# A two-layer transformer stack on one core: loads in pieces, queries blanked by ScalarE, smaller chunks of maxima, sums of the rotated keys on GpSimd, and another order of the steps

**Profile.** How to read it: one execution, slowest core, us unless ns; L and a number is a source line. 1 busy time by engine, 2 the same in 40 slices (tenths; PEclk the granted TensorE clock), 3 DMA queues, 4 the chain that set the end, 5 groups by cost and what they waited for, 6 DMA issues and landing times.

```text
span 364.9 us, 5099 instructions
## 1 busy us (share of the span) xinstructions
PE 314.7 (86%) x1880; PEld 139.6 (38%) x1880; DVE 267.6 (73%) x693; ACT 158.9 (44%) x180; POOL 51.4 (14%) x40
## 2 busy tenths in 40 slices
PE   7817999999998997588778888989999999999990
PEld 2404334577775572233112212322223244354630
...
GB/s 203 270 289 56 14 25 2 56 1 2 1 2 115 5 12 0 89 0 55 133 0 2 7 1 2 100 81 2 195 2 0 9 1 2 0 0 2 30 0 29
DMA packets 13448, 16.35 MB, mean 45 GB/s; under 512 B 3568, under 2 KB 12016, under 8 KB 13040
## 3 DMA queue, kind: packets, MB, share of 16 engines
...
## 4 chain that ended last, share of the span: by engine, by line
PE 42%; DVE 26%; issue 17%; DMA 5%; POOL 4%; ACT 3%; SPq 1%; POOLq 0%; DVEq 0%; ACTq 0%
PE pairs_ps L557 28%; DVE mx L1044 7%; PE out_ps L557 6%; PE misc_ps L557 4%; DVE mx L1048 3%; DMA qT<-qpl 3%; DMA qT<-mpl 3%; POOL pT L520 3%; DVE ACC L1214 2%; ACT pT L851 2%; DVE turned L932 1%; DVE XN L960 1%; POOL rstd L492 1%; DVE rest L932 1%; DVE ACC L932 1%
## 5 line engine op out<-in xcount | busy, mean ns | idle before, releaser
L851 ACT ACTIVATE pT<-pairs_ps 128x1024 f32<-128x1024 f32 (+1 forms) x96 | 94.4, 1022 | 84.3 <-PE pairs_ps L557 83.5
L1044 DVE TENSOR_REDUCE mx<-pairs_ps 128x2 f32<-128x1024 f32 x64 | 74.3, 1216 | 0.6 <-PE pairs_ps L557 0.3
L557 PE MATMUL pairs_ps<-experts,hid 128*128 128x128 f32 (+1 forms) x352 | 62.2, 334 | 0.1
L492 POOL TENSOR_TENSOR rstd<-var,consts 128x4 f32<-128x4 f32 x14 | 14.6, 1044 | 263.9 <-DVE var L952 134.9
L557 PEld LDWEIGHTS pairs_ps<-experts,hid 128*128 128x128 f32 x352 | 44.9, 192 | 16.0 <-issue 16.0
L557 PE MATMUL misc_ps<-ones,zeros 128*128 128x512 bf16 x138 | 43.2, 427 | 3.2 <-POOL ones L544 2.5
L557 PE MATMUL pairs_ps<-XT,experts 128*128 128x512 f32 x96 | 45.3, 614 | 0.6 <-DVE mx L1048 0.5
L557 PE MATMUL out_ps<-pT,V 128*32 128x512 f32 x256 | 33.3, 603 | 0.0
L1048 DVE TENSOR_REDUCE mx<-pairs_ps 128x8 f32<-128x616 f32 x32 | 23.7, 793 | 12.3 <-PE pairs_ps L557 12.3
L520 POOL TENSOR_SCALAR pT<-pT 77x1024 f32<-77x1024 f32 x8 | 24.9, 3126 | 38.0 <-ACT pT L851 38.0
L1214 DVE SCALAR_TENSOR_TENSOR X<-pairs_ps,gw,X 128x128 f32<-128x128 f32 x64 | 18.0, 344 | 16.0 <-PE pairs_ps L557 15.8
...
## 6 DMA issues: line engine op xcount, KB each, us to landing
qT<-qpl SPq DMA_DIRECT2D x36, 128.0 KB, 2.5
...
kT<-kpl SPq DMA_DIRECT2D x12, 128.0 KB, 2.5
...
qT<-zeros SPq DMA_DIRECT2D x6, 128.0 KB, 6.3
...
```

Of the source, the lines that this page charges most:

```text
L492: return pool.tensor_tensor(out, a, c, op)
L557: return nc.tensor.matmul(out, lhsT, rhs, start=start, stop=stop)
L851: nc.scalar.activation(pT[n % PT_BUFS][0:rows_, 2 * (p % 2):2 * (p % 2) + 2, :], pair_ps(step)[0:rows_, :, :], ACT.Exp, scale=SCALE[layer] ...
L1044: V_.tensor_reduce(mx[k][:, t, :, p % n], ps[:, :, :], AX.X, ALU.max).then_inc(pairs.read_sem(step), 1)
```

**Old kernel.**

- median of 3 runs: 365.19 us (364.46 to 366.49)
- the profiled execution: 366.7 us
- its span, first to last instruction: 364.9 us
- mean granted clock of TensorE: 0.944
- busy: TensorE, VectorE, ScalarE, GpSimd: 314.7, 267.6, 158.9, 51.4 us
- DMA: 16.35 MB

**Computes.**

```python
x = x + xattn0(layernorm(x), ctx, ctx)     # 16 heads of 8 features, 77 context keys, softmax
x = x + ffn0(layernorm(x))                 # 8 experts, hidden 256, relu squared, the best 2 per token, softmax weights
x = x + xattn1(ctx, layernorm(x))          # softmax, NaN guards, then layernorm(z + x) * gamma + beta
x = x + ffn1(x)                            # a block of its own:
#   q, k = rope(src @ Wq), rope(src @ Wk_c @ Wk);  v = src @ Wv_c @ Wv
#   y = rmsnorm(src + softmax(q k^T / sqrt(8)) v @ Wo)           512 keys
#   out = rmsnorm(y + shared_swiglu(y) + sum of 2 of 8 experts of one group, weighted)
```

**Modification.** LOAD gets a piece number: f0 and f0y come in two pieces by columns, f1 in four. The zeros of qT come from two copies at ScalarE's start instead of from DMAs on SyncE; SyncE's stack of queries waits for them. PV takes 9 columns of the values in place of 32, and out_ps is cleared once by VectorE, so the clearing of the value tails goes. The chunks of maxima are 4 and 4 pairs in layer 0 (8 before), 8 in layer 1 (as before) and 2, 4 and 2 in layer 2 (4 and 4 before). KP's three two-input instructions are on GpSimd and its casts on ScalarE; QS stays on VectorE. On SyncE the second batch's input is loaded before a row of biases. ORDER and both tables of products are replaced.

```diff
@@ constants and tables @@
-CHUNK = (8, 8, 4)
+PIECES = {"wb": 1, "rows": 1, "trig": 1, "f0": 2, "f0y": 2, "f1": 4}
...
 ORDER = """
-    LOAD rows, LOAD f0, FILL q0, LOAD trig, STAT n0 0, FILL k1, NORM n0 0, FILL c0, STAT n0 1, CKV 0, NORM n0 1,
+    FILL c0, STAT n0 0, NORM n0 0, FILL k1, LOAD f0y 0, STAT n0 1, CKV 0, NORM n0 1, XT n0 0, QS 0 0, XT n0 1, QS 0 1,
...
+CHUNKS = (((0, 4), (4, 4)), ((0, 8),), ((0, 2), (2, 4), (6, 2)))
-SUM_ON_POOL = False
+SUM_ON_POOL = ("KP",)
+KEYS_BY_ACT = False
 OWN_PLACES = """
-    CKV 0 18, QS 0 0 3, XT n0 1 2, SMAX 0 0 0 0 10, MTR 0 0 0 5, MTR 0 1 0 1, OTR 0 0 2 1, MTR 1 0 0 1, XT n2 1 3,
+    CKV 0 10, QS 0 0 1, XT n0 1 3, QS 0 1 3, SMAX 0 0 0 0 10, MTR 0 0 0 6, ST 0 0 0 0 1, MTR 0 1 0 1, ST 0 1 0 0 1,
...
-FIRST_PRODUCTS = 8
+FIRST_PRODUCTS = 2
@@ chunks of maxima @@
 def pairs_of(layer, c):
-    return c * CHUNK[layer], CHUNK[layer]
+    return CHUNKS[layer][c]
+def chunk_of(layer, p):
+    return max(c for c, (first, _) in enumerate(CHUNKS[layer]) if first <= p)
...
 def ST(step, layer, b, p, kt):
-    if p % CHUNK[layer] == 0 and kt == 0:
-        pe.wait_ge(*max_turn(layer, b, p // CHUNK[layer]))
+    if p == pairs_of(layer, chunk_of(layer, p))[0] and kt == 0:
+        pe.wait_ge(*max_turn(layer, b, chunk_of(layer, p)))
@@ SyncE @@
 def FILL(step, name):
-    if kind == "q":
-        for s in (6, 7):
-            sp.dma_start(slot(qT[i], s, N), zeros[:, :]).then_inc(filled[name], 16)
 def QS(step, layer, b):
+    sp.wait_ge(queries_blank, b + 1)
...
-sp.dma_start(rows0[:, :], d_rows0.partition_broadcast(P)).then_inc(loaded["rows0"], 16)
 sp.dma_start(X[1][:, :, :], d_x[1]).then_inc(loaded["x1"], 16)
+sp.dma_start(rows0[:, :], d_rows0.partition_broadcast(P)).then_inc(loaded["rows0"], 16)
@@ GpSimd @@
 def KP(step, b):
-    if SUM_ON_POOL:
+    if "KP" in SUM_ON_POOL:
         rotation(step)
-pool.memset(V[b][:, :, :, DH + 1:VW], 0.0)
@@ TensorE, PV @@
+elif kt == 0:
+    pe.wait_ge(blanked, 1)
-vals = V[b][:, kt, h, :] if layer == 2 else Vc[layer][b][0:rows_, h, :]
-last = mm(out_ps[j * VW:(j + 1) * VW, :], vals, pT[n % PT_BUFS][0:rows_, j, :],
+vals = V[b][:, kt, h, 0:DH + 1] if layer == 2 else Vc[layer][b][0:rows_, h, 0:DH + 1]
+last = mm(out_ps[j * VW:j * VW + DH + 1, :], vals, pT[n % PT_BUFS][0:rows_, j, :],
           start=(kt == 0), stop=(kt == KT_OF[layer] - 1))
@@ ScalarE @@
 def KP(step, b):
-    if SUM_ON_POOL:
+    if "KP" in SUM_ON_POOL:
         cast_parts(step)
-def LOAD(step, name):
+def LOAD(step, name, k):
-    if name == "f1":
+    if name == "f1" and k == 0:
         act.wait_ge(*pairs.full(("FY", B - 1, E // 2 - 1)))
-    nc.scalar.dma_start(to, src).then_inc(loaded[name], 16)
+    width = to.shape[1] // PIECES[name]
+    cols = slice(k * width, to.shape[1] if k == PIECES[name] - 1 else (k + 1) * width)
+    nc.scalar.dma_start(to[:, cols], src[:, cols]).then_inc(loaded[name], 16)
...
+act.wait_ge(planes_set, 1)
+for b in range(B):
+    blank = zeros[:, :].bitcast(F32).unsqueeze(1).broadcast_to([P, 2 * T, N // 2])
+    nc.scalar.copy(qT[b][:, :, :].bitcast(F32), blank).then_inc(queries_blank, 1)
@@ VectorE @@
 def rotate(step, b, planes, high, high_turn):
     tt(turned[b][:, :], ps[:, 0, :], cosT, ALU.mult)
     tt(rest[b][:, :], ps[:, 1, :], sinT, ALU.mult).then_inc(pairs.read_sem(step), 1)
-    if SUM_ON_POOL:
+    if step[0] in SUM_ON_POOL:
         return
...
-V_.memset(Vc[layer][b][0:C, :, DH + 1:VW], 0.0)
+V_.memset(out_ps[:, :], 0.0).then_inc(blanked, 1)
```

More of the change, by code:

```diff
@@ L359, in after @@
             return done[kind], nth[(base.get(kind, kind),) + args]
-        rotations = [s for s in schedule if s[0] == "KP" or s[:2] == ("QS", 2)]
+        rotations = [s for s in schedule if s[0] in SUM_ON_POOL and (s[0] == "KP" or s[1] == 2)]
         def planes_of(step):
@@ L386, in build @@
         loaded = {n: sem(f"{n}_loaded") for n in ("x0", "x1", "consts", "wa", "rows0", "rows", "trig", "f0", "f0y", "wb", "f1")}
-        filled = {n: sem(f"{n}_filled") for n in ("c0", "c1", "k0", "k1", "q0", "q1")}
+        filled = {n: sem(f"{n}_filled") for n in ("c0", "c1", "k0", "k1")}
         emptied = [sem(f"max_rows{b}_emptied") for b in range(B)]
@@ L395, in build @@
         blanked = sem("blanks_set")
+        queries_blank = sem("queries_blank")
         planes_set = sem("planes_set")
@@ L415, in max_turn, with slot, stack @@
             return max_stacked[m % 2], 16 * (m // 2 + 1)
+        def slot(stack, s, width, first=0, n=HP):
+            return bass.AP(stack, s * HP * width + first * width, [[8 * HP * width, 16], [width, n], [1, width]])
+        def stack(engine, to, planes, part_of, width, high, mid, low, landed):
+            for part, ready in enumerate((high, mid, low)):
+                engine.wait_ge(*ready)
+                for s, k in enumerate(part_of):
+                    if k == part:
+                        engine.dma_start(slot(to, s, width), planes[part][:, :]).then_inc(landed, 16)
         block = ctx.enter_context(nc.Block())
@@ L420, in _ @@
         def _(sp):
-            def slot(stack, s, width, first=0, n=HP):
-                return bass.AP(stack, s * HP * width + first * width, [[8 * HP * width, 16], [width, n], [1, width]])
             def FILL(step, name):
@@ L440, in ZQ @@
                 sp.dma_start(slot(qT[b], ROW_OF_MAX[2], N), zeros[:, :]).then_inc(emptied[b], 16)
[L442 to L447 removed]
             def QS(step, layer, b):
[L450 removed]
+                sp.wait_ge(queries_blank, b + 1)
+                stack(sp, qT[b], qpl[b], Q_PART, N, after("QHI", layer, b), after("QMID", layer, b), after("QLO", layer, b),
                       q_stacked[b])
             def KP(step, b):
[L454 removed]
+                if KEYS_BY_ACT:
+                    return
+                stack(sp, kT[b], kpl[b], K_PART, N, after("KHI", b), after("KMID", b), after("KLO", b), k_stacked[b])
             def CKV(step, layer):
[L457 removed]
+                stack(sp, kTc[layer], cpl[layer], K_PART, B * CP, after("CHI", layer), after("CMID", layer), after("CLO", layer),
                       c_stacked[layer])
@@ L532, in KP @@
             def KP(step, b):
-                if SUM_ON_POOL:
+                if "KP" in SUM_ON_POOL:
                     rotation(step)
             def QS(step, layer, b):
-                if SUM_ON_POOL and layer == 2:
+                if "QS" in SUM_ON_POOL and layer == 2:
                     rotation(step)
```

153 lines of the change are left out of this document (72 added, 81 removed).

**Outcome.** The kernel now needs 0.79% less time.

The kernel after takes 364.29 us in the median of 20 runs (360.35 to 369.30), the one before 365.30 (363.22 to 367.17) in as many on the same chip, so the medians differ by 1.0. The runs of the new kernel lie in two groups of ten, at 360 to 363 with a mean granted clock of 0.95 and at 365 to 369 with 0.935, and the ratio leaves out eight of the slower ten: **0.9921, 95% interval 0.9895 to 0.9946**, a gain of 2.9 us where 6.3 were forecast. The profiled execution took 363.04 us with a span of 361.2 (before 366.7 and 364.9).

The account below looks back on a forecast made before the run. Five stages with different limits: head queues and loads, TensorE in experts and rest, VectorE between. Terms -5.6 + 10.5 - 16.5 + 13.8 - 8.5 = -6.3 on a 364.9 span, in proportion 358.9 us; range 348 to 369.

Parts of the forecast that it names:

- A: Stage from the kernel's start to the first expert product, 64.1 us before; forecast -5.6, from -9 to +4.
- the second wait: In the head, TensorE stops at batch 1's first maximum until its query stack lands at 27 to 28.5.
- B: Stage of layer 0's experts, 71.8 us before; layer 1's batch 0 attention moves in, forecast +10.5, from +6 to +15.
- C: Stage from the experts to the first layer-2 maximum, 48.0 us before; work leaves VectorE, forecast -16.5.
- The open path: Before the first layer-2 maximum: norm, transpose, copy, projection and cast no longer covered by maxima, about 1.8 us.
- the keys' chain: Keys' rotation alternating between GpSimd and ScalarE, 5.6 us; VectorE saves 3.1 and waits 5.6, +2.5 before layer-2 maxima.
- D: Stage of layer 2's row maxima, 97.8 us before; VectorE and TensorE receive work, forecast +13.8, from +10 to +18.
- E: Rest after layer 2's maxima, 83.2 us before; scores and PVs leave, forecast -8.5, from -4 to -11.
- Blanking and PV: ScalarE's two blanking copies at its start and PVs of 9 columns, still beside each other: both costed at nothing.
- no change: Rival, chance 0.12: four added chunks of maxima make TensorE wait for their DMAs, +6, time 364.9.
- The slower one: Rival, chance 0.16: loads hold batch 1's stack, then the maxima's first DMAs, 7.99 us each; time 368.5.
- The larger gain: Rival, chance 0.20: TensorE's expert-stage waits better filled (+5), loads and stack alternate so the head gives 8.5; about 350.5.

Follow-up runs that it names:

- the spread ones: Changed kernel with its block of loads taken apart, each piece behind a step of layer 0's attention on ScalarE: 355.59 us, ratio 0.9756 to the kernel before.

**Why the prediction was right and wrong.**

**A, the step that failed.** It is the sentence "Little stands against it, as only half of f0y is in flight by then", with the loads "behind the second query cast at about 17". The shorter first chain was taken off the start of the first stack (15.08 to 13.1) and not off the cast, and the loads were put behind the cast's end. They go out when the cast begins, at 14.93 both, and so did f0y in the kernel before, at 16.47:

```profile
16.46 0.69 ACT L827 ACTIVATE qpl<-misc_ps,consts 128x512 bf16<-128x512 f32 x1 [1.28 <-PE misc_ps L557]
```

By 14.93 SyncE had begun only three of batch 0's six DMAs (13.63, then one each 0.6 us). The third and all behind it landed in 6.1 to 9.1 us, where the sum has 2.5, the median over the whole kernel before and not the 7.4 of its head. Batch 0 started at 25.98 in place of 20. Of these 6 us part came back, for the second wait that I had counted did not follow: by 31.64 batch 1 had landed too, and the first exponential came at 35.16 in place of 31.5. Hence -2.7 in place of -5.6. That the loads cause it is shown by the spread ones: 2.4 us to land and 7.8 us off the head, more than the 2.9 that A lacked.

By the Trainium skill (DMA: Bandwidth & Descriptors, section Queues, rings and completion order) an engine takes turns between the rows it has work for, a whole packet at a time. In the prediction I read this as equal bytes a turn. The DMA queues of the kernel after (packets, MB, share; the first is SyncE's, the second ScalarE's):

```profile
q1 hardware_dynamic: 12048, 10.12, 10.6%
q10 hardware_dynamic: 1584, 5.38, 4.8%
```

SyncE's packets hold 840 bytes in the mean, ScalarE's 3.4 KB. If turns are these packets, 0.77 MB of stack passes while four times as much of the loads could, that is, behind all 1.92 MB. The late landing agrees with this and not with equal bytes. So does the run with the loads behind batch 0: its last four stack DMAs, 0.52 MB, would by half of the 243 GB/s from 19.3 to 32 us have passed in about 4.3 us (an estimate), and the last took 10.7. But no run changed the size of packets, and no row shows that the packets counted here are those of the turns, so this is argued and not shown.

**B, the stretch right in size, its cause wrong, and the rest missed.** The step "four of its guards are on GpSimd, 3.13 each and in a row" gave a stretch of 14.5 us, and TensorE has 15.0 from the first of those scores (122.26) to the end of the last PV (137.27). GpSimd's guards are as long as forecast:

```profile
123.87 11.88 POOL L527 TENSOR_SCALAR pT<-pT 77x1024 f32<-77x1024 f32 x4 [23.93 <-ACT pT L860]
```

Yet they don't set it: without them B is 0.8 shorter. The scores, PVs, last expert products and products of ones by zeros in TensorE's program order fill 13.2 of the stretch, and where the latter are taken away VectorE's hold on the buffers shows instead. Of the 3.3 that I missed 0.5 lie in it; the rest lies outside it and is mostly work: TensorE's busy time in B rose from 69.31 to 81.18, by 11.9, its idle time only from 2.5 to 4.4. Outside it stand some nine added products of ones by zeros (about 2.4, at 0.82 for three), KVW, which was behind B (0.9), and 1.1 more of waiting for VectorE's maxima (2.0 in the list above, 0.9 before). These are 4.4 and not 2.8, and no run took one of them out: this part is read from the rows and not shown.

**C, right in its gaps, and in its size partly by luck.** -16.7 for -16.5. The open path and the keys' chain stand on VectorE as said, 2.33 us before its first query instruction (for 1.8) and 5.19 us (for 5.6); the second, the chain on GpSimd:

```profile
165.19 0.69 DVE L947 TENSOR_TENSOR turned<-pairs_ps,trig 128x512 f32<-128x512 f32 x1 [5.19 <-issue]
```

GpSimd's three sums took 1.26, 1.15 and 1.15, as its two-input instruction of the earlier trace rows (1.27), not as its guards; the first of them:

```profile
160.08 1.26 POOL L499 TENSOR_TENSOR turned<-turned,rest 128x512 f32<-128x512 f32 x1 [6.40 <-DVE rest L947]
```

But VectorE's work fell by 23.5 us (44.41 to 20.92), 3.2 more than the 20.3 of the pieces named, and its idle time rose by 6.8, to 10.38, where the forecast has 3.8 more. A third gap had no term, 2.08 us in front of the first layer-2 maximum. While VectorE stood for the keys, TensorE stood for 3.54, and from 167 to 179 its granted clock was 0.50; that is when it forms the values and the first scores of layer 2. In the run with the keys' sums on VectorE this gap is 2.09, so the keys' gap alone does not make it:

```profile
166.53 0.44 PE L563 MATMUL pairs_ps<-kTc,qT 64*128 64x77 bf16 x8 [3.54 <-DVE rest L947]
```
```profile
178.31 1.23 DVE L1060 TENSOR_REDUCE mx<-pairs_ps 128x2 f32<-128x1024 f32 x1 [2.08 <-PE pairs_ps L563]
```

The two misses of about three microseconds cancel.

**D, right in size, and again of two misses.** +14.6 for +13.8. VectorE's work rose by 8.3 (10.0 forecast) and its idle time by 6.3 (3.8 forecast). The gap in batch 1 is 1.80 us (for 2.0):

```profile
232.03 0.69 DVE L947 TENSOR_TENSOR turned<-pairs_ps,trig 128x512 f32<-128x512 f32 x1 [1.80 <-issue]
```

So 2.0 of wait against 3.1 of work was the right price as far as it went. What it left out is TensorE: with the sums on VectorE there is a wait of 1.68 in the same place, for a projection at half the clock. In the old order, where in batch 1 nothing stands between the keys and the queries, the sums on GpSimd are a loss; whether they are a gain in the new one is not shown.

**E, too careful.** -12.7 for -8.5. I let a routed sum and the waits for the last chunk bring back the 2.5 of projection and transposes. TensorE's idle time fell from 11.1 to 9.7 instead, and its busy time by 11.3.

**Blanking and PV, right.** ScalarE's two copies end at 6.2, three us before its next work, a copy of the context keys at 9.36:

```profile
4.28 1.89 ACT L930 COPY qT<-zeros 128x2048 f32<-128x2048 f32 x1
```

PVs of 9 columns have records of 595 ns in the mean, and eight of them take 1.05 us; so they still run beside each other.

```profile
L563 PE MATMUL out_ps<-pT,V 128*9 128x512 f32 x256 | 33.6, 595 | 0.0
```
```profile
234.13 1.05 PE L563 MATMUL out_ps<-pT,V 128*9 128x512 f32 x8
```

Of the rivals, none came as told. The 364.9 of no change is nearest to the measured median, and by luck: its reason did not hold. The slower one had the right cause, loads in front of small DMAs, and the wrong number of waits: one of 8.93, not two of 8. The larger gain was there to be had in A, by other places of the loads (10.6 off the head with the spread ones, where it had 8.5), but B's waits were no shorter than I thought. The added chunks, the reason for no change, didn't hold TensorE: among its waits in D none is for a DMA of maxima.
